# Routing on one core: part of the top-2 choice moved into the attention's drain, expert weights applied in the last sums, slot marks written column by column

### Which function is being tuned?

```python
logits = x @ gate_w.T
probs = jax.nn.softmax(logits, axis=-1)
rw, sel = jax.lax.top_k(probs, TOP_K)
rw = rw / rw.sum(axis=-1, keepdims=True)
def per_expert(e, we1, we2, we3):
    fm = (sel.T == e).ravel()
    pos = jnp.cumsum(fm) - 1
    slot_idx = jnp.where(fm & (pos < cap), pos, cap)
    buf = jnp.zeros(cap + 1, jnp.int32).at[slot_idx].set(ar_flat)
    flat = buf[:cap]
    tok, slot = flat % T, flat // T
    xs = x[tok]
    h = jax.nn.silu(xs @ we1.T * (xs @ we3.T)) @ we2.T
    w = jnp.where(ar_cap < fm.sum(), rw[tok, slot], 0.0)
    return tok, h * w[:, None]
out = jnp.zeros((T, H), x.dtype).at[toks.ravel()].add(contribs.reshape(-1, H))
x = x + out
```

### What does the change do?

The choice becomes a helper over a range of batches. It is called for batches 0 to 12 in the drain of the attention, behind the router rows of the last batch but one and ahead of the last batch's residual, and for the other three behind the barrier. The expert numbers (iota) are loaded during the attention. The weights no longer pass through the one-hot matmuls (two groups of 24 columns instead of four); expert results leave PSUM unscaled, and the last sums multiply by the token's weight as they add. The marks of the places are made by 32 comparisons of 128x128 with one column each as the scalar operand, instead of four of 128x1024 with broadcast operands.

```diff
+        eq, lg2 = sb("eq", [P, B, E]), sb("lg2", [P, B, E])
+        iota = sb("iota", [P, E])
+        oh = sb("oh", [P, TOPK, B, E])
+        cand = sb("cand", [P, B, E])
+        tops = [sb(f"tops{i}", [P, B]) for i in range(3)]
+        SOON = B - 3
+
+        def over_e(t, n):
+            return bc(t.rearrange("p (b a) -> p b a", a=1), [P, n, E])
+
+        def choose(v, link, first, last):
+
+            n, part = last - first, slice(first, last)
+            for c in range(TOPK):
+                src = logits if c == 0 else lg2
+                link(v.tensor_reduce(tops[c][:, part], src[:, part], AX, ALU.max))
+                link(v.tensor_tensor(eq[:, part], src[:, part], over_e(tops[c][:, part], n), ALU.is_equal))
+                link(v.scalar_tensor_tensor(cand[:, part], eq[:, part], -100.0,
+                                            bc(iota[:].rearrange("p (a e) -> p a e", a=1), [P, n, E]), ALU.mult, ALU.add))
+                link(v.tensor_reduce(tops[2][:, part], cand[:, part], AX, ALU.min))
+                link(v.tensor_tensor(oh[:, c, part], cand[:, part], over_e(tops[2][:, part], n), ALU.is_equal))
+                if c == 0:
+                    link(v.scalar_tensor_tensor(lg2[:, part], oh[:, 0, part], -3e38, logits[:, part], ALU.mult, ALU.add))
...
                             sp.wait_ge(cleared, 1)
+                            sp.dma_start(iota[:], rope_in[:, 4 * HD:4 * HD + E]).then_inc(iota_loaded, 16)
...
                 rows_x(bK)
+                dve.wait_ge(iota_loaded, 16)
+                dve.wait_ge(lg_out, SOON)
+                choose(nc.vector, Link(dve, pick_link), 0, SOON)
                 residual(bL, g0)
...
-                sp.dma_start(iota[:], rope_in[:, 4 * HD:4 * HD + E]).then_inc(iota_loaded, 16)
...
                 pool.wait_ge(rows_zero, 16 * TOPK * B)
+                pool.wait_ge(ws_ready, 1)
...
-                        if u == 0:
-                            act.wait_ge(ws_ready, 1)
                         act.wait_ge(y_done, u + 1)
                         if u >= 4:
                             act.wait_ge(landed[u % 4][0], 16 * (u // 4))
-                        n = column(u, 0)
-                        nc.scalar.activation(ys[u % 4][0][:], bank[BY[0]][:], ACT.Copy,
-                                             scale=w_slot[:, n:n + 1]).then_inc(y_act, 1)
+                        nc.scalar.activation(ys[u % 4][0][:], bank[BY[0]][:], ACT.Copy).then_inc(y_act, 1)
...
-                def over_e(t, n=B):
-                    return bc(t.rearrange("p (b a) -> p b a", a=1), [P, n, E])
-
-                def largest(s):
-
-                    src = logits if s == 0 else lg2
-                    rlink(v.tensor_reduce(m[s][:], src[:], AX, ALU.max))
-                    rlink(v.tensor_tensor(eq[:], src[:], over_e(m[s][:]), ALU.is_equal))
-                    rlink(v.scalar_tensor_tensor(cand, eq[:], -100.0,
-                                                 bc(iota[:].rearrange("p (a e) -> p a e", a=1), [P, B, E]),
-                                                 ALU.mult, ALU.add))
-                    rlink(v.tensor_reduce(m[2][:], cand, AX, ALU.min))
-                    rlink(v.tensor_tensor(oh[:, s], cand, over_e(m[2][:]), ALU.is_equal))
-
-                dve.wait_ge(iota_loaded, 16)
-                largest(0)
-                rlink(v.scalar_tensor_tensor(lg2[:], oh[:, 0], -3e38, logits[:], ALU.mult, ALU.add))
-                largest(1)
+                choose(v, rlink, SOON, B)
                 v.tensor_copy(ohb[:], oh[:]).then_inc(rt_oh, 1)
-                v.tensor_tensor(rw[0][:], m[1][:], m[0][:], ALU.subtract).then_inc(rt_diff, 1)
+                v.tensor_tensor(rw[0][:], tops[1][:], tops[0][:], ALU.subtract).then_inc(rt_diff, 1)
                 dve.wait_ge(rt_tot, 2)
...
-                dve.wait_ge(rt_exp, 1)
-                rlink(v.tensor_scalar(m[2][:], rw[1][:], 1.0, None, ALU.add))
-                rlink(v.reciprocal(m[3][:], m[2][:]))
-                rlink(v.tensor_scalar(wk[:, 0:B], m[3][:], 1024.0, None, ALU.mult))
-                rlink(v.tensor_tensor(wk[:, B:SB], rw[1][:], wk[:, 0:B], ALU.mult))
-                rlink(v.tensor_copy(wh[:], wk[:]))
-                rlink(v.tensor_tensor(wl[:], wk[:], wh[:], ALU.subtract))
                 dve.wait_ge(const_made, 2)
                 flat_hot = half_hot[:].rearrange("p s e t -> p s (e t)")
-                v.memset(parts4[:, 0:B, 3, :], 0.0)
-                v.tensor_copy(parts4[:, B:SB, 3, :], flat_hot[:, B:SB, :]).then_inc(hot_made, 1)
-                for n, t in enumerate((token1, wh, wl)):
-                    v.tensor_tensor(parts4[:, :, n, :], flat_hot,
-                                    bc(t[:].rearrange("p (s a) -> p s a", a=1), [P, SB, 2 * E]), ALU.mult)\
-                        .then_inc(hot_made, 1)
-                for i in range(4):
-                    s = slice(8 * i, 8 * i + 8)
-                    v.tensor_tensor(spot_hot[:, s, :], bc(slots[:].rearrange("p (a n) -> p a n", a=1), [P, 8, P]),
-                                    bc(spot[:, s].rearrange("p (s a) -> p s a", a=1), [P, 8, P]), ALU.is_equal)\
-                        .then_inc(hot_made, 1)
+                v.memset(parts2[:, 0:B, 1, :], 0.0)
+                v.tensor_copy(parts2[:, B:SB, 1, :], flat_hot[:, B:SB, :]).then_inc(hot_made, 1)
+                v.tensor_tensor(parts2[:, :, 0, :], flat_hot,
+                                bc(token1[:].rearrange("p (s a) -> p s a", a=1), [P, SB, 2 * E]), ALU.mult)\
+                    .then_inc(hot_made, 1)
+                for s in range(SB):
+                    ins = v.tensor_scalar(spot_hot[:, s, :], slots[:], spot[:, s:s + 1], None, ALU.is_equal)
+                    if s % 8 == 7:
+                        ins.then_inc(hot_made, 1)
                 dve.wait_ge(found_done, 1)
-                rlink(v.tensor_copy(found[:].rearrange("p a n -> p (a n)"), bank[BF][:, 0:8 * E]))
+                rlink(v.tensor_copy(found[:].rearrange("p a n -> p (a n)"), bank[BF][:, 0:4 * E]))
                 flat_spare = spare[:].rearrange("p e t -> p (e t)")
                 v.tensor_scalar(src_row[:], found[:, 0], -1.0, 0.0, ALU.add, ALU.max).then_inc(rows_ready, 1)
                 rlink(v.scalar_tensor_tensor(unused[:], found[:, 0], 0.5, flat_spare, ALU.is_lt, ALU.mult))
-                rlink(v.scalar_tensor_tensor(unused[:], found[:, 3], -float(TOPK), unused[:], ALU.add, ALU.add))
+                rlink(v.scalar_tensor_tensor(unused[:], found[:, 1], -float(TOPK), unused[:], ALU.add, ALU.add))
                 v.scalar_tensor_tensor(dst_row[:], found[:, 0], float(TOPK), unused[:], ALU.mult, ALU.add).then_inc(ws_ready, 1)
-                rlink(v.tensor_tensor(w_slot[:], found[:, 1], found[:, 2], ALU.add))
-                v.tensor_scalar(w_slot[:], w_slot[:], 1.0 / 1024, None, ALU.mult).then_inc(ws_ready, 1)
+
+                dve.wait_ge(rt_exp, 1)
+                rlink(v.tensor_scalar(tops[2][:], rw[1][:], 1.0, None, ALU.add))
+                rlink(v.reciprocal(wk[:, 0:B], tops[2][:]))
+                rlink(v.tensor_tensor(wk[:, B:SB], rw[1][:], wk[:, 0:B], ALU.mult))
...
-                        n = column(u, 1)
-                        v.tensor_scalar(ys[u % 4][1][:], bank[BY[1]][:], w_slot[:, n:n + 1], None, ALU.mult)\
-                            .then_inc(y_dve, 1)
...
-                    v.tensor_tensor(x[:, b, :], x[:, b, :], yg[b % NY][:, 0, :], ALU.add).then_inc(y_first, 1)
+                    v.scalar_tensor_tensor(x[:, b, :], yg[b % NY][:, 0, :], wk[:, b:b + 1], x[:, b, :], ALU.mult, ALU.add)\
+                        .then_inc(y_first, 1)
                     dve.wait_ge(y_first, b + 1)
-                    v.tensor_tensor(x[:, b, :], x[:, b, :], yg[b % NY][:, 1, :], ALU.add).then_inc(y_summed, 1)
+                    v.scalar_tensor_tensor(x[:, b, :], yg[b % NY][:, 1, :], wk[:, B + b:B + b + 1], x[:, b, :],
+                                           ALU.mult, ALU.add).then_inc(y_summed, 1)
...
-                        pe.wait_ge(hot_made, 5 + s // 8)
-                    ins = nc.tensor.matmul(bank[BF][:, 0:8 * E], spot_hot[:, s, :],
-                                           parts4[:, s].rearrange("p a n -> p (a n)"), start=(s == 0), stop=(s == SB - 1))
+                        pe.wait_ge(hot_made, 3 + s // 8)
+                    ins = nc.tensor.matmul(bank[BF][:, 0:4 * E], spot_hot[:, s, :],
+                                           parts2[:, s].rearrange("p a n -> p (a n)"), start=(s == 0), stop=(s == SB - 1))
                 ins.then_inc(found_done, 1)
```

More of the change, by code:

```diff
@@ L928, in build @@
             row_stored = [sem(f"row_stored{i}") for i in range(2)]
+            iota_loaded, pick_link = sem("iota_loaded"), sem("pick_link")
             gw_loaded, gw_high, gw_split, w_loaded, w_hi, w_lo, w_stored = (
@@ L1831, in build @@
             w_all = sb("w_all", [P, 2, 3 * KT * EH], F16, part)
[L1833 to L1837, removed]
```

(25 more changed lines are left out.)

### What does the profiler show before the change?

The page is one execution under the profiler, slowest core; times in us unless marked ns, Lnnn a source line. Parts: engine busy times, 40 slices in busy tenths (PEclk is TensorE's granted clock), DMA queues, the critical chain, the costliest instruction groups (busy, mean ns, idle before and its releaser), DMA issues. The chain is left out here.

```text
span 1063.8 us, 25081 instructions
## 1 busy us (share of the span) xinstructions
PE 882.1 (83%) x8708; PEld 525.5 (49%) x8732; DVE 762.4 (72%) x1499; ACT 675.5 (63%) x1174; POOL 543.5 (51%) x616
## 2 busy tenths in 40 slices
PE   4666888999985799999999999999999998825920
PEld 3443334444442356655665665566656665514710
DVE  5899788888861476777777778777777778554536
ACT  5786956767652377767776776777777767502610
POOL 2453472000026466567666756675677565414750
PEclk9878899999998899999999999999999999955965
DMA  9973020000008211001101100111011000054669
GB/s 312 377 241 109 1 79 1 0 0 0 0 1 294 94 37 37 22 27 47 33 17 44 45 25 20 44 35 35 20 45 35 30 17 14 22 186 131 209 238 384
DMA packets 56496, 87.97 MB, mean 83 GB/s; under 512 B 7152, under 2 KB 29680, under 8 KB 55408
## 3 DMA queue, kind: packets, MB, share of 16 engines
q1 hardware_dynamic: 50288, 70.35, 19.5%
q0 software_dynamic: 3840, 12.59, 3.5%
q10 hardware_dynamic: 2304, 4.20, 1.0%
HBM read 59.06 MB, written 27.79 MB: 82 GB/s over the span
## 5 line engine op out<-in xcount | busy, mean ns | idle before, releaser
L1052 POOL TENSOR_TENSOR sm<-sm,mx 128x512 f32<-128x512 f32 x128 | 130.4, 1040 | 125.5 <-DVE mx L1326 125.5
L1143 ACT ACTIVATE pT<-bank 128x512 f32<-128x512 f32 x256 | 139.3, 601 | 28.2 <-PE bank L1527 23.0
L1321 DVE TENSOR_TENSOR sm<-bank,amask 128x512 f32<-128x512 f32 x128 | 82.3, 685 | 55.2 <-PE bank L1513 54.5
L1331 DVE TENSOR_REDUCE mxa<-bank 128x4 f32<-128x512 f32 x128 | 82.1, 683 | 16.4 <-PE bank L1513 16.0
L649 POOL TENSOR_TENSOR rr<-sc,root 128x1 f32<-128x1 f32 x16 | 8.8, 551 | 162.0 <-DVE sc L751 162.0
L262 PE MATMUL bank<-attn_w,xTp 128*128 128x512 f16 x192 | 75.7, 394 | 9.7 <-ACT qkf L1154 7.1
L1555 PE MATMUL bank<-pT,vaug 128*32 128x128 f32 x2048 | 82.5, 279 | 0.4 <-ACT pT L1143 0.4
L1136 ACT ACTIVATE sm<-sm 128x512 f32<-128x512 f32 x128 | 77.2, 636 | 7.6 <-POOL sm L1052 7.3
L1326 DVE TENSOR_REDUCE mx<-sm 128x4 f32<-128x512 f32 x128 | 81.2, 676 | 0.0
L263 PE MATMUL bank<-attn_w,xTp 128*128 128x512 f16 x192 | 75.3, 392 | 0.0
L264 PE MATMUL bank<-attn_w,xTp 128*128 128x512 f16 x192 | 74.9, 390 | 0.0
(11 more groups left out here) (298 smaller groups left out, 2389.3 us busy)
## 6 DMA issues: line engine op xcount, KB each, us to landing
yrows<-oad SPq DMA_DIRECT2D x32, 256.0 KB, 3.0
attn_w<-yrows SPq DMA_DIRECT2D x16, 512.0 KB, 9.0
w_raw<-experts_dram SPq DMA_DIRECT2D x16, 288.0 KB, 2.9
wsplit<-w_two SPq DMA_DIRECT2D x16, 288.0 KB, 2.1
w_all<-wsplit SPq DMA_DIRECT2D x2, 2304.0 KB, 12.7
x<-x_dram SPq DMA_DIRECT2D x16, 256.0 KB, 8.1
ctxT<-ctxT_dram SPq DMA_DIRECT2D x16, 256.0 KB, 5.4
raw<-ffn_gate_dram SPq DMA_DIRECT2D x4, 1024.0 KB, 9.1
```

The lines of the kernel that those rows point to most:

```text
L1052: nc.gpsimd.tensor_tensor(sm4[n % 4][:], sm4[n % 4][:], bc(mx4[n % 4][:].rearrange("p (h a) -> p h a", a=1), [P, 4, P]), ALU.subtract).the ...
L1143: nc.scalar.activation(pT[at % 4][:].rearrange("p h q -> p (h q)"), bank[BP[n % 2]][:], ACT.Copy if n < 8 else ACT.Exp).then_inc(t_out, 1)
L1321: nc.vector.tensor_tensor(sm4[n % 4][:], bank[BS[n % 2]][:].rearrange("p (h k) -> p h k", h=4), bc(amask[b.p][:].rearrange("p (a k) -> p a ...
L1331: nc.vector.tensor_reduce(mxa[:, e, 4 * u:4 * u + 4], bank[BS[e]][:].rearrange("p (h k) -> p h k", h=4), AX, ALU.max)\
```

### How fast was the old version?

| what | value |
|---|---|
| time, median of 3 (lowest to highest) | 1065.29 us (1065.1 to 1066.23) |
| profiled execution: its own time, its span | 1065.59 us, 1063.8 us |
| busy share PE / DVE / ACT / POOL | 83% / 72% / 63% / 51% |
| barrier after the attention ends, about | 942.7 us |
| first gather issued, last store issued | 966.84 us, 1026.93 us |
| weights of the experts issued; us until landed | 943.1 and 943.6 us; 9.7 and 15.8 |
| a unit on PE at 974.56 to 982: its 16 transposes, one of 24 matmuls | 1.89 us, 0.11 us |
| the same from 982 us on | 1.05 us, 0.06 us |

### What was predicted before the run?

It took DVE's routing behind the barrier, then POOL's back-to-back transfers, as the bound, so the row indices' arrival counts. Gains of 7.8 us less 2.0 us lost in the drain gave 5.8 us: 1059.5 us, between 1056.5 and 1062.0.

### What happened to the run time?

The kernel needs nearly the same time, 0.33% less.

| | before | changed |
|---|---|---|
| time, median of 20 runs each (lowest to highest) | 1065.46 us (1063.23 to 1068.52) | 1061.82 us (1059.27 to 1065.9) |
| ratio, 95% interval | | 0.9967, 0.9957 to 0.9977 |
| profiled execution: its own time, its span | 1065.59 us, 1063.8 us | 1062.57 us, 1060.8 us |

The kernel became faster by 0.33%, about 3.5 us (2.5 to 4.6 by the interval). The forecast was 5.8 us.

A forecast was written before the change was run, and what follows sets the result against it.

The forecast's parts named there:

- GpSimd's series of 48 indirect transfers: After the row indices: the transfers run back to back, so all that follows moves with the first of them.
- The early load of iota: Behind the barrier, ahead of the choice: the load goes, 1.7 us gained.
- the choice behind the barrier: Three batches instead of 16 behind the barrier: 4.3 us falls to an estimated 2.5 us, 1.8 us gained.
- The six weight operations and two of the three products: DVE's path to the row indices: the operations going gains 1.4 us, two products going 1.7 of 2.60 us.
- The place marks: Behind the barrier: 32 narrow comparisons at an estimated 0.10 us, TensorE following at similar pace, gain about 1.2 us.
- The drain of the attention's last batches: Ahead of the last residual: choice of 13 batches, about 3.9 us, against 1.88 us idle; 2.0 us delays the barrier.
- The last sums, now with a multiplication: At the kernel's end: the weighted sums should cost as much as the plain ones.
- TensorE at the lower clock through the experts: Strongest way to slower: expert units take about 6.1 us against POOL's 5.1, twelve cost some 12 us, 1071 us; slower 0.04.

### Why the forecast had the direction right and the size too large

The forecast time, 1059.5 us with a range of 1056.5 to 1062.0, still holds the measured 1061.82 us, but only just: the path was right, one term of the sum had the wrong sign, and that the time falls inside is owed to the width of the range.

The main cause of the gain is that the expert weights no longer pass through the one-hot matrices. With this part alone the kernel of before fell from 1066.58 to 1061.86 us, ratio 0.9959 (0.9946 to 0.9972), which is, within the intervals, as much as the whole change gained (0.9967, 0.9957 to 0.9977); in the traces the first gather came 3.46 us sooner with it, of the 3.84 us of the whole change. Six small operations and two of three products went from DVE's path to the row indices: from the last of the operations they share with the kernel before to the first place mark 4.36 us became 1.29 us, and the matmuls behind the marks ended 0.3 us sooner. The other parts nearly cancel each other: the early load and the shorter choice behind the barrier give 1.7 us each, the delay of the last batch takes 2.4 us and the narrow marks 0.7 us.

Point by point:

- That GpSimd's series of 48 indirect transfers passes every shift on to the end was right. The series took 60.09 us before and 60.07 us after. With the choice made twice in the drain the first gather came 3.89 us later and the kernel went back to 1067.32 us, with 1066.58 us for the one before.
- The early load of iota was priced at 1.7 us: from the last batch's residual to the first operation of the choice behind the barrier 11.08 us became 9.37 us. Right.
- Of the choice behind the barrier 1.8 us were to go: eleven operations took 4.3 us and take 2.6 us. Right.
- The six weight operations and two of the three products were to save 3.1 us: 3.07 us. Right.
- The place marks were the step that failed. They were to gain 1.2 us, by a pace of 0.10 us for each of 32 narrow comparisons. They take 0.163 us each, 5.21 us instead of 4.55, and with the shorter matmuls counted in, the stretch from the first mark to the read of the found indices grew from 5.46 to 5.80 us: 1.5 us worse than forecast. The 0.10 us came from one operation on 32 values with constants in the instruction; a comparison of 128 with a column of scalars is another form. Cut in halves of 64 values, they took 0.146 us each, so an estimated 0.13 us is paid for each such instruction beside its values. The wide form of before took 1.14 us for eight blocks, 0.142 us for each. With the wide form put back, the stretch took 5.14 us and the first gather came 0.66 us sooner. The Trainium skill, "VectorE: DVE Perf Modes", section "The TRN2 errata — SBUF-src ops pay a fixed extra latency per instruction", says that the cost comes per instruction and not as a factor, and so advises large tiles; the halves agree. Its formula of 58 cycles and a quarter cycle for each value would give an estimated 0.09 us for 128 values. The same section of the Trainium skill adds that the formula comes out too low for a large copy, whose fixed part was measured as about 150 cycles, an estimated 0.16 us. The 0.163 us measured here decides.
- The drain of the attention's last batches was to lose 2.0 us, by what of the moved choice its idle gap of 1.88 us does not hold; it lost 2.40 us. The choice of 13 batches took 4.34 us, from 931.98 to 936.32, not 3.9, because one of its eleven operations took 0.81 us instead of 0.32 (below).
- The sum corrected by these two terms, 5.8 - 1.5 - 0.4 = 3.9 us, is the 3.84 us by which the first gather moved, measured from the last batch but one's residual. At the end 3.6 us are left in the traces and 3.5 us in the times.
- The last sums, now with a multiplication, were to cost as much as the plain ones; they take 0.75 us each instead of 0.69. Most of that comes out of a wait: ahead of each of the last seven batches DVE waited 0.44 to 0.50 us for the rows read back before, and waits 0.34 to 0.38 us now, so only the last pair's 0.12 us can reach the end. The rest of the 0.3 us lost between the last store and the end is open, since this stretch differs by 0.7 us among executions with the same sums.
- TensorE at the lower clock through the experts was the way feared to a slower time. It did not come: the six last slices of the granted clock read 9, 6, 6, 9, 6, 5 tenths after the change and 9, 5, 5, 9, 6, 5 before, with a 9 both times in the slice from about 981 to 1008 us, in the midst of the experts, and no store waited longer than the 0.3 us between issues.

What the moved choice was worth stands by itself: put back behind the barrier it gives DVE 1.85 us more to do there and the drain 2.3 us less. The first gather came 0.45 us sooner, and the kernel took 1062.09 us, ratio 0.9958 (0.9943 to 0.9973). So the drain's idle time of 1.88 us was too small for a choice of 4.3 us, and work moved there paid more than it saved. The times do not part this variant from the changed kernel; the trace does.

### What carries over to other kernels?

Work moved ahead of a barrier is free only as far as the engine's idle gap there reaches; compare the gap, 1.88 us here, with the work, 4.3 us, before counting the gain behind the barrier. When one wide operation is split into many narrow ones, price them by a row of the same form (a column of scalars, the same type), as an operation of another form may have a lower fixed cost. Where values need not decide an address, as weights here, take them off the path that makes the addresses.

### What did the runs show of the hardware?

A VectorE operation was held up by one of GpSimd. In the changed kernel GpSimd subtracts in these microseconds (POOL's timeline):

```profile
932.80 1.21 POOL L1095 TENSOR_TENSOR xs<-l4x,xs 128x512 f16<-128x512 f32 x1 [1.98 <-ACT xs L1208]
```

It ends at 934.01. VectorE's comparison of two tiles, begun at 933.38, ends at 934.19 after 0.81 us; the reduction ahead of it, with one input, ran within the same time at its usual 0.32 us, and when the choice was repeated behind it, with GpSimd idle, the same comparison took 0.32 us. In the three other runs that have the choice in the drain (with wide marks, with two choices, with halved marks) it took 0.81 us too. Another comparison of two tiles, the second operation of the choice in the run that has all of it behind the barrier, begun at 944.25, took 0.50 us instead of 0.36, beside a GpSimd operation that reads a tile (POOL's timeline of that run):

```profile
944.24 0.29 POOL L1954 TENSOR_SCALAR_AFFINE_SELECT tri<-tri 128x128 bf16<-128x128 bf16 x1
```

The Trainium skill, "SBUF — State Buffer", section "Who interferes with whom", says that VectorE and GpSimd share a pair of ports as an exclusive lock, against VectorE operations with two SBUF inputs where GpSimd's operation reads SBUF, and that the later one blocks until the other is done; the traces agree, with 0.49 us lost in the one case and 0.14 us in the other.

The other surprise was the fixed price of narrow comparisons with a column of scalars: 0.163 us for 128 values of two bytes, 0.146 us for 64. Whether the column as the operand, the comparison, the type or the long series makes it dearer than the 0.10 us of one operation on 32 values with constants was not tried.
